# A decode pipeline of depth two on GpSimd, with transposes, weight merges and the token scatter of the first half done in another way

## The edit

On GpSimd every buffer of the decode is doubled (three for the picked values): the indices of the next tile are loaded while a tile is decoded, the comparison for value j+1 is issued ahead of the addition of value j, and an instruction waits only for the one whose data it needs. The scatters move into tile 6, before its addition 10, and the gathers into tile 11, before its addition 4.
In layer 0's attention the probabilities are first divided by their sums in place (one head on ScalarE, the other on VectorE), and then turned by true transposes; the diagonal matrices go. The merges are done in an order in which four consecutive ones use four different 32-row blocks of TensorE, where before 12 in a row used the same one. Some tiles share memory (the router's scores with the experts' hidden tiles, a result buffer with a LoRA operand). Of the diff, with lines that only move memory or rename a buffer's place left out:

```diff
@@ -40,10 +40,11 @@
 CHUNKS = [slice(n, min(n + 512, TAIL)) for n in range(0, TAIL, 512)]
 WPARTS = DC + GROUP // P
 TOPK = 2
+MERGES = [(2 * (n % 4) + (n // 4) % 2, n // 8) for n in range(E * WPARTS)]
 SLOTS = (T * TOPK + E * (P - 1)) // P
 YB = 4
-MOE_BELOW = 70144
-XT_BELOW = 73216
+MOE_BELOW = 64000
+XT_BELOW = 71680
 LUT = 16
 
 H1 = 16
...
@@ -109,9 +110,9 @@
         count = sb(ctx, "count", [P, SLOTS], F32)
 
         lut = sb(ctx, "lut", [P, LUT], F32)
-        ix = sb(ctx, "ix", [P, D], I32)
-        pick = sb(ctx, "pick", [P, 2, D], F32)
-        dec = sb(ctx, "dec", [P, D], F32)
+        ix = sb(ctx, "ix", [P, 2, D], I32)
+        pick = sb(ctx, "pick", [P, 3, D], F32)
+        dec = sb(ctx, "dec", [P, 2, D], F32)
 
         PS = ctx.enter_context(nc.psum_tensor("PS", [P, 8, 512], F32))
 
...
@@ -134,22 +134,24 @@
             gB = sb(s, "gB", [R, E], F32)
             gW = sb(s, "gW", [P, DC, E], F32)
             gF = sb(s, "gF", [P, DC, E], F32)
-            rt = sb(s, "rt", [P, 6, NT, E], F32)
+            routes = sb(s, "routes", [P, 9, NT, E], F32)
+            rt, ahead = routes[:, 0:6], routes[:, 6:9]
             rm = sb(s, "rm", [P, 4, NT], F32)
             rev = sb(s, "rev", [P, NT, E], F32)
-            ahead = sb(s, "ahead", [P, 3, NT, E], F32)
             tiles = sb(s, "tiles", [P, 3, E], F32)
             tiles_i = sb(s, "tiles_i", [P, E], I32)
             past = sb(s, "past", [P, SLOTS, E], F32)
             owner = sb(s, "owner", [P, SLOTS], F32)
             owner_i = sb(s, "owner_i", [P, SLOTS], I32)
-            sg0 = sb(s, "sg0", [P, 2, GROUP], F32)
+            over = routes[:].rearrange("p a t e -> p (a t e)")
+            sg0 = over[:, 0:2 * GROUP].rearrange("p (a n) -> p a n", a=2)
             hf = sb(s, "hf", [P, 2, GROUP], F32)
             gA = hf[0:R].rearrange("p a n -> p (a n)")
-            hT = sb(s, "hT", [P, 2, GROUP // P, P], F32)
-            ys = sb(s, "ys", [P, 2, D], F32)
+            hT = over[:, 2 * GROUP:4 * GROUP].rearrange("p (a c n) -> p a c n", a=2, c=GROUP // P)
+            ys1 = sb(s, "ys1", [P, D], F32)
             lA = sb(s, "lA", [E * R, D + GROUP], F32)
             lB = sb(s, "lB", [E * R, 2, 2, D], F32)
+            ys = (lA[:, 0:D], ys1[:])
         with ExitStack() as s:
             s.enter_context(nc.sbuf_tensor("below_WM", [P, MOE_BELOW // 4], F32))
             WM = sb(s, "WM", [P, E, WPARTS, D], F32)
...
@@ -228,11 +229,11 @@
         S = {n: sem(n) for n in (
             "x_in0 x_in1 x_in2 x_in3 gam_in lut_in kv_in0 kv_in1 kv_in2 ident "
             "dve_own pool_own sqrt_in sqrt_done "
-            "q_ready s_ready nmax_ready exp_done r_ready rdg_ready pt_done pt_a pt_b pv0_done o0_used stats0 "
+            "q_ready s_ready nmax_ready exp_done r_ready p_ready0 p_ready1 pt_done pt_a pt_b pv0_done o0_used stats0 "
             "xn_ready xt_done xt_out router_in gW_ready gmerge lg_done rt_e rexp chosen counted slots_ready owners_ready "
             "zero_ready zeroed lora_in w_in merge_done merged x_sorted xs_in0 xs_in1 xs_turned xT_ready g_done silu_done h_ready "
             "h_turned hT_ready y_done y_out y_saved0 y_saved1 yg_in0 yg_in1 yg_in2 yg_in3 combined "
-            "w1l_saved w1_in w1_hi w1_ready g1_done silu1_done u1_used h1_hi h1_ready y1_done y1_added "
+            "w1_in w1_hi w1_ready g1_done silu1_done u1_used h1_hi h1_ready y1_done y1_added "
             "xn1_ready xt1_done xt1_hi xt1_lo "
             "bias_in wk_in wv_in wkv_hi wkv_ready c_in0 c_in1 c_hi c_ready kv_done kv_used kp_ready kt_done kt_out kt_saved0 kt_saved1 "
             "vmx_ready vt_done vdg_ready svb_done v_ready "
...
@@ -354,7 +355,7 @@
                 if j + 2 < SLOTS:
                     slots_in(j + 2)
                 sp.wait_ge(S["y_out"], j + 1)
-                sp.dma_start(ys_d[j * P:(j + 1) * P], ys[:, j % 2]).then_inc(S[f"y_saved{j % 2}"], 16)
+                sp.dma_start(ys_d[j * P:(j + 1) * P], ys[j % 2]).then_inc(S[f"y_saved{j % 2}"], 16)
             for par in range(2):
                 sp.wait_ge(S[f"y_saved{par}"], 16 * ((SLOTS + 1 - par) // 2))
 
...
@@ -429,14 +430,16 @@
                 if n is not None:
                     sp.wait_ge(S["w1_ready"], n)
                     sp.sem_inc(S["sp_passed"], 1)
-                sp.wait_ge(S["w1_saved"], 16 * WPARTS * g + 16 * WPARTS)
+                for par in range(2):
+                    sp.wait_ge(S[f"w1_saved{par}"], 8 * WPARTS * g + 8 * WPARTS)
                 sp.dma_start(WR[:], w1_d[bass.ds(g, 1)].rearrange("o p c n -> p (o c) n")).then_inc(S["w1_in"], 16)
 
             group_in(0, None)
             with sp.Fori(1, NG1 - 1) as g:
                 group_in(g, g)
             sp.wait_ge(S["w1_ready"], NG1 - 1)
-            sp.wait_ge(S["w1l_saved"], 16 * len(CHUNKS))
+            for par in range(2):
+                sp.wait_ge(S[f"w1_saved{par}"], 8 * WPARTS * (NG1 - 1) + 16 * ((len(CHUNKS) + 1 - par) // 2))
             for half in range(2):
                 sp.dma_start(WR[:, 0:DC, half * GROUP:half * GROUP + LAST],
                              w1l_d[:, 0:TAIL - D].rearrange("p (c a n) -> p c a n", c=DC, a=2)[:, :, half]).then_inc(S["w1_in"], 16)
...
@@ -461,37 +464,51 @@
                            allow_small_or_imprecise_dtypes=True).then_inc(S["ident"], 1)
             gp.dma_start(lut[:], a["lut"].partition_broadcast(P)).then_inc(S["lut_in"], 16)
             gp.wait_ge(S["lut_in"], 16)
-            ch = Chain(gp, S["pool_own"], passed=S["gp_passed"])
-            per = 2 * LUT - 1
-
-            def look_up(k, n):
-
-                gp.wait_ge(S["ix_in"], 16 * k + 16)
-                gp.sem_inc(S["gp_passed"], 1)
-                ch.enter(4 + per * k)
-                for j in range(LUT):
-                    dst = dec[:, 0:n] if j == 0 else pick[:, j % 2, 0:n]
-                    ch.link(nc.gpsimd.tensor_scalar(dst, ix[:, 0:n], float(j), lut[:, j:j + 1], ALU.is_equal, ALU.mult))
-                    if j:
-                        ch.link(nc.gpsimd.tensor_tensor(dec[:, 0:n], dec[:, 0:n], pick[:, j % 2, 0:n], ALU.add))
-
-            def decode(g, c, first, k):
-
-                gp.dma_start(ix[:], a["idx"][bass.ds(g, 1), :, c].rearrange("o p n -> p (o n)")).then_inc(S["ix_in"], 16)
-                if not first:
-                    gp.wait_ge(S["w1_saved"], 16 * k)
-                look_up(k, D)
-                gp.dma_start(w1_d[bass.ds(g, 1), :, c].rearrange("o p n -> p (o n)"), dec[:]).then_inc(S["w1_saved"], 16)
-
-            def decode_tail(i, cols):
-                k, n = (NG1 - 1) * WPARTS + i, cols.stop - cols.start
-                gp.dma_start(ix[:, 0:n], a["idx_tail"][:, cols]).then_inc(S["ix_in"], 16)
-                if i == 0:
-                    gp.wait_ge(S["w1_saved"], 16 * k)
-                else:
-                    gp.wait_ge(S["w1l_saved"], 16 * i)
-                look_up(k, n)
-                gp.dma_start(w1l_d[:, cols], dec[:, 0:n]).then_inc(S["w1l_saved"], 16)
+            per, full = 2 * LUT - 1, (NG1 - 1) * WPARTS
+
+            def columns(k):
+                return D if k < full else CHUNKS[k - full].stop - CHUNKS[k - full].start
+
+            def indices_in(k):
+                if k >= full + len(CHUNKS):
+                    return
+                if k >= 2:
+                    gp.wait_ge(S["pool_own"], 4 + per * (k - 1))
+                src = a["idx"][k // WPARTS, :, k % WPARTS] if k < full else a["idx_tail"][:, CHUNKS[k - full]]
+                gp.dma_start(ix[:, k % 2, 0:columns(k)], src).then_inc(S[f"ix_in{k % 2}"], 16)
+
+            def weights_free(k):
+                if k >= 2:
+                    gp.wait_ge(S[f"w1_saved{k % 2}"], 16 * (k // 2))
+
+            def decode(k, between=None):
+
+                base, n = 4 + per * k, columns(k)
+                here, value = ix[:, k % 2, 0:n], dec[:, k % 2, 0:n]
+
+                def chosen(j, dst):
+                    return nc.gpsimd.tensor_scalar(dst, here, float(j), lut[:, j:j + 1], ALU.is_equal, ALU.mult)
+
+                if k == 0:
+                    indices_in(0)
+                indices_in(k + 1)
+                gp.wait_ge(S[f"ix_in{k % 2}"], 16 * (k // 2) + 16)
+                weights_free(k)
+                chosen(0, value).then_inc(S["pool_own"], 1)
+                gp.wait_ge(S["pool_own"], base)
+                chosen(1, pick[:, 1, 0:n]).then_inc(S["pool_own"], 1)
+                for j in range(1, LUT):
+                    if between and j == between[0]:
+                        between[1]()
+                    if j + 1 < LUT:
+                        if j >= 2:
+                            gp.wait_ge(S["pool_own"], base + 2 * j - 2)
+                        chosen(j + 1, pick[:, (j + 1) % 3, 0:n]).then_inc(S["pool_own"], 1)
+                    gp.wait_ge(S["pool_own"], base + 2 * j)
+                    nc.gpsimd.tensor_tensor(value, value, pick[:, j % 3, 0:n], ALU.add).then_inc(S["pool_own"], 1)
```

(52 more changed lines are left out.)

## The computation

```python
def reference(x, ctx_2048, ...):
    # layer 0: 8-head cross attention over channels (x: 4 x 512 x 512, ctx_2048: 4 x 512 x 512, q/k/v of 64 x 512 a head)
    def _L0_xattn_ref(q, k, v, gamma):
        ...
        qk = jnp.einsum('bhdq,bhdl->bhql', qh, kh) * scale
        sm = jax.nn.softmax(qk, axis=-1)
        ret = jnp.einsum('bhql,bhdl->bhdq', sm, vh)
        ...
    # layer 0: mixture of 8 experts, the best 2 of each token, LoRA of rank 16 on every weight
    def _L0_ffn_ref(x, gate_weight, ...):
        ...
        routing_weights, selected = jax.lax.top_k(probs, TOP_K)
        ...
        gup = jnp.einsum('th,eho->teo', xf, gate_up_proj)
        gup = gup + SCALING * jnp.einsum('ter,eor->teo', jnp.einsum('th,erh->ter', xf, gup_lora_A), gup_lora_B)
        gates, h = jnp.split(gup, 2, axis=-1)
        h = jax.nn.silu(gates) * h
        out = jnp.einsum('tei,eih->teh', h, down_proj)
        out = out + SCALING * jnp.einsum('ter,ehr->teh', jnp.einsum('tei,eri->ter', h, down_lora_A), down_lora_B)
        out_sel = jnp.take_along_axis(out, selected[:, :, None], axis=1)
        y = jnp.einsum('tkh,tk->th', out_sel, routing_weights)
        ...
    # layer 1: 16-head attention over all 2048 tokens, q, k, v and the probabilities rounded to 8 bits
    def _L1_xattn_ref(x, cond, Wq, bq, Wkv, bkv, Wp, bp):
        ...
        attn = jnp.einsum('bhqd,bhkd->bhqk', q, k)
        attn = jax.nn.softmax(attn.astype(jnp.float32), axis=-1)
        attn = _fq_unsigned(attn, axis=-1)
        out = jnp.einsum('bhqk,bhkd->bhqd', attn, v)
        ...
    # layer 1: gated MLP (1376 wide) whose weights are indices into a table of 16 values
    def _L1_ffn_ref(x, lut, gate_idx, up_idx, down_idx):
        def _ghost_linear(x, idx, lut):
            w = lut[idx]
            return jnp.einsum('bsh,oh->bso', x, w)
        gate = _ghost_linear(x, gate_idx, lut)
        up = _ghost_linear(x, up_idx, lut)
        h = jax.nn.silu(gate) * up
        return _ghost_linear(h, down_idx, lut)
    x = x + _L0_xattn_ref(_layernorm(x, axis=-1), ctx_2048, ctx_2048, L0_xattn_gamma)
    x = x + _L0_ffn_ref(_layernorm(x, axis=-1), ...)
    x = x + _L1_xattn_ref(_layernorm(x, axis=-1), ctx_2048, ...)
    x = x + _L1_ffn_ref(_layernorm(x, axis=-1), ...)
    return x
```

## Baseline

| what | value |
|---|---|
| median of 3 runs | 2311.36 us (2311.03 to 2313.59) |
| the profiled execution's own time | 2308.32 us |
| its span | 2306.8 us |
| mean granted TensorE clock | 0.913 |
| TensorE busy | 1928.9 us (84%) |
| VectorE busy | 1608.9 us (70%) |
| ScalarE busy | 1061.4 us (46%) |
| GpSimd busy | 1808.0 us (78%) |
| chain that ended last | VectorE 41%, TensorE 19%, GpSimd 0% |

### Profiler output for the unedited kernel

One profiled execution on the slowest core, in us unless ns is written; L12 is line 12 of the kernel. 1 busy time (PEld: TensorE's weight loads), 2 busy tenths in 40 slices (PEclk: granted clock), 3 DMA queues, 4 the chain that ended last, 5 costly groups with the idle time before them and its releaser, 6 DMA issues.

```text
span 2306.8 us, 40844 instructions
## 1 busy us (share of the span) xinstructions
PE 1928.9 (84%) x14598; PEld 1298.0 (56%) x14598; DVE 1608.9 (70%) x2831; ACT 1061.4 (46%) x1622; POOL 1808.0 (78%) x1167
## 2 busy tenths in 40 slices
PE   5999979799995446465888888888888899999997
PEld 3555573344444335343566656555665667777775
DVE  6877745222227899898999999999999684343333
ACT  3444420011112111113999999999999622111120
POOL 6877788788888588888888888888788888888700
PEclk9999955699997767677999999999999899999998
DMA  3443410422224622102001100110011010101001
GB/s 105 135 152 119 147 36 35 148 95 92 91 83 130 167 58 59 44 25 55 27 27 41 30 18 27 41 30 27 28 41 41 11 36 11 37 28 37 10 12 73
DMA packets 91129, 138.86 MB, mean 60 GB/s; under 512 B 42720, under 2 KB 44784, under 8 KB 90176
## 3 DMA queue, kind: packets, MB, share of 16 engines
q1 hardware_dynamic: 80576, 102.57, 14.4%
q0 software_dynamic: 10368, 33.83, 4.6%
HBM read 84.34 MB, written 49.94 MB: 58 GB/s over the span
## 4 chain that ended last, share of the span: by engine, by line
DVE 41%; PE 19%; issue 3%; ACT 1%; DMA 0%; DVEq 0%; POOL 0%; SPq 0%; ACTq 0%
DVE sc L1581 26%; PE PS L273 6%; PE PS L275 6%; PE PS L274 6%; DVE pt L1594 2%; DVE ki L1422 1%; DVE ksc L1417 1%; DVE kf L1433 1%; DVE vii L1498 1%; DVE HL L1266 1%; DVE ksc L1418 1%; DVE ksc L1421 1%; PE PS L855 1%; DVE kd L1441 1%; PE PS L844 1%
## 5 line engine op out<-in xcount | busy, mean ns | idle before, releaser
L474 POOL TENSOR_SCALAR pick<-ix,lut 128x512 f32<-128x512 int32 (+1 forms) x495 | 996.1, 2012 | 104.0 <-POOL dec L476 97.3
L476 POOL TENSOR_TENSOR dec<-dec,pick 128x512 f32<-128x512 f32 (+1 forms) x495 | 638.2, 1289 | 91.9 <-POOL pick L474 91.9
L1581 DVE TENSOR_SCALAR_CACHE_REDUCE sc<-PS,nsq 128x1024 f32<-128x1024 f32 x512 | 634.7, 1277 | 4.3 <-PE PS L844 3.8
L1089 ACT ACTIVATE ei<-sc,nb 128x2048 int16<-128x2048 f32 x256 | 523.5, 2045 | 15.9 <-DVE nb L1586 14.2
L844 PE MATMUL PS<-KS,QS 96*128 96x512 bf16 x1024 | 312.6, 388 | 84.8 <-DVE sc L1581 65.4
L855 PEld LDWEIGHTS PS<-idb,ei 128*128 128x128 bf16 x4096 | 245.3, 98 | 103.2 <-ACT ei L1089 42.4
L855 PE MATMUL PS<-idb,ei 128*128 128x128 bf16 x4096 | 274.9, 220 | 17.3 <-ACT pt L1097 15.7
L1097 ACT COPY pt<-PS 128x512 int32<-128x512 int32 x448 | 250.3, 621 | 1.0 <-PE PS L855 1.0
L868 PEld LDWEIGHTS PS<-VK,pt 128*128 128x128 f16 x4096 | 140.3, 96 | 60.2 <-issue 0.4
L972 ACT COPY xT<-PS 128x512 f32<-128x512 f32 x39 | 22.8, 586 | 302.8 <-PE PS L696 302.8
L474 POOL TENSOR_SCALAR dec<-ix,lut 128x512 f32<-128x512 int32 (+1 forms) x33 | 67.7, 2052 | 115.8 <-DMA ix<-in_idx 101.9
(11 more groups left out here) (213 smaller groups left out, 3183.8 us busy)
## 6 DMA issues: line engine op xcount, KB each, us to landing
xs_scratch<-WM SPq DMA_DIRECT2D x39, 256.0 KB, 3.7
xs<-xs_scratch SPq DMA_DIRECT2D x39, 256.0 KB, 2.8
ys_scratch<-ys SPq DMA_DIRECT2D x39, 256.0 KB, 2.0
WM<-in_gup SPq DMA_DIRECT2D x8, 1024.0 KB, 7.2
ix<-in_idx POOLq DMA_DIRECT2D x30, 256.0 KB, 3.3
w_scratch<-dec POOLq DMA_DIRECT2D x30, 256.0 KB, 2.4
WR<-w_scratch SPq DMA_DIRECT2D x5, 1536.0 KB, 6.4
kt_scratch<-kts SPq DMA_DIRECT2D x48, 128.0 KB, 2.1
```

Source lines behind the costliest of these rows:

```text
L474: ch.link(nc.gpsimd.tensor_scalar(dst, ix[:, 0:n], float(j), lut[:, j:j + 1], ALU.is_equal, ALU.mult))
L476: ch.link(nc.gpsimd.tensor_tensor(dec[:, 0:n], dec[:, 0:n], pick[:, j % 2, 0:n], ALU.add))
L1089: nc.scalar.activation(ei[:, k % 2], sc[:, k % 4], ACT.Exp, bias=nb[:, k % 4:k % 4 + 1], scale=-1.0, accum_out=es[:, par, q:q + 1]).then_i ...
L1581: nc.vector.tensor_scalar(sc[:, k % 4, half * 1024:(half + 1) * 1024], score_slot(half), nsq[:, par, q:q + 1], FMAX, ALU.mult, ALU.min, ac ...
```

## Forecast, written ahead of the run

Layer 0's attention was taken as bound by TensorE, and the experts' start as set by the scatters. Sum: 2311 - 36.5 (scatters) - 5 (attention) + 3 (projections) - 2 (MLP) = about 2271 us, range 2244 to 2300.

## Timing with the edit

Change in run time: -2.2%.

The changed kernel took 2260.31 us (median of six runs, 2249.12 to 2263.65) against 2309.41 us before: a ratio of 0.9782, 95% interval 0.9766 to 0.9797, so 2.0% to 2.3% shorter. The execution that the profiler took lasted 2250.95 us and is one of the two shortest of the six; the other four lie at 2260 to 2264 us.

What follows compares the result with a forecast made beforehand.

Steps and rivals of the forecast that it cites:

- The attention of layer 0, counted as 5 us: Layer 0's attention: TensorE's step falls to 3.6 us, but ScalarE's loop takes 4.3 us, so the stage gains only 5 us.
- the four ScalarE passes at 0.69 us each: Layer 0's attention loop: copy, two exponentials and scaling between sets of transposes, at the exponential's 0.69 us each, 2.76 us.
- 1.54 us were counted: Layer 0's attention loop: eight transposes at 1.34 us and some 0.2 us of hand-overs, added to ScalarE's passes.
- 4.32 us a step: Layer 0's attention before the change: TensorE's matmuls of 133.5 + 74.7 + 68.2 us over 64 steps, taken as the bound.
- The scatters 36.5 us earlier against the slots: At the sort: GpSimd, without its waits, reaches the new place before the slots are known; scatters begin 36.5 us earlier.
- The merges at 31 us, done before the scatters: Before layer 0's experts: 48 merges take about 31 us from 357 us, ending near 388 us before the scatters land.
- The 2.56 us for four: Merges before layer 0's experts: four leave in 2.56 us where the 32-row block changes, the basis for all 48.
- A denser GpSimd costs VectorE 3 us in the projections: Projections: a denser GpSimd disturbs VectorE's work a little, adding 3 us by the author's own estimate.
- 2 us back in the MLP: MLP: the denser GpSimd ends earlier there, which gives some 2 us back.

## Afterwards

### Why the prediction was right on the time, and where its terms missed

The time, 2260 us against a forecast of 2271 us, and the main cause were right: the experts of layer 0 start 55.4 us earlier (383.6 us instead of 439.0 us), because GpSimd's scatters of the tokens to their experts start 55.3 us earlier and the merges of the LoRA products into the expert weights are done before these have landed. From the first scatter to the experts' first transpose it takes 44.7 to 45.0 us in the kernel before, in the changed one and in every variant in which the scatters came last; in the two in which the merges came last, the transpose follows 1.0 us behind them. Neither half does much alone: with the new turning of the probabilities alone the slots (each token's place among the experts' inputs) were known 17.5 us earlier and the kernel gained 4 us, with the new place of the scatters alone the scatters came 21.0 us earlier and it gained 7 us. With the merges alone put back the experts started 22.1 us later and the kernel took 2281.6 us.

That the total came so near is in part luck. The forecast counted a saving of 40 us; 49 us was measured. The attention and the slots together gave 14 us that it had not counted, and the medians show only 9 us of them. In the profiled execution the kernel keeps the 55 us of the experts' start; four of the six executions are some 10 us longer than that one, and where they lose it was not profiled.

- **The attention of layer 0, counted as 5 us: missed, it gave 13.5 us.** The term was mis-sized. The mechanism, a loop through ScalarE, is there: a step took 4.05 us before, with TensorE busy for all of each 40 us stretch from 60 to 220 us, and takes 3.73 us now, with TensorE waiting for the scaling. Over the steady steps this makes 17 us, of which the first six steps, slower than before, take 4 us back. One turn of the loop in the timeline of the changed kernel (start us, us), from one set of transposes to the next:

```profile
263.27 1.09 PE L568 MATMUL PS<-idf,pr 128*128 128x128 f32 x8 [0.57 <-ACT pr L953]
...
264.40 0.58 ACT L960 COPY PT<-PS 128x512 f32<-128x512 f32 x1 [1.18 <-PE PS L568]
...
264.88 0.69 ACT L947 ACTIVATE pr<-PS,nmx 128x512 f32<-128x512 f32 x1
...
265.55 0.69 ACT L947 ACTIVATE pr<-PS,nmx 128x512 f32<-128x512 f32 x1
...
266.21 0.73 ACT L953 ACTIVATE pr<-pr,rsm 128x512 f32<-128x512 f32 x1
...
267.00 1.09 PE L568 MATMUL PS<-idf,pr 128*128 128x128 f32 x8 [0.57 <-ACT pr L953]
```

  The prediction added the four ScalarE passes at 0.69 us each, their length; but from start to start they are 0.48, 0.67, 0.66 and 0.79 us apart, since a pass starts before the one in front has ended. The eight transposes and the hand-over take 264.40 - 263.27 = 1.13 us, where 1.54 us were counted. The base was off as well: 4.32 us a step was the sum of the busy times of three groups of matmuls, which overlap in part, over the whole stage with its start, and the steady step took 4.05 us.
- **The scatters 36.5 us earlier against the slots: right, the reason only half.** They now follow the slots by 0.3 us. The prediction put this down to the waits that the decode lost, and gave the new place no price of its own. Of the 36.5 us, the place inside the sixth tile brings 21.0 us with the old decode (measured alone); the other 15.5 us need a faster decode, and with the slots now known at 338.4 us GpSimd had to be there 34.5 us sooner than the 373.0 us of the place alone. With each instruction waiting for the one before it and each tile for its indices, GpSimd came to its place at 357.6 us; only with the indices loaded ahead and depth two was it there at 331.1 us, before the slots at 338.4 us. Of these 26 us, 22 us are waiting at the beginning of five tiles, for their indices and for the store of the tile before; depth two takes 0.02 us off the 0.09 us between two instructions, some 3 us over the 169 of that stretch (an estimate from these two).
- **The slots: 5.6 us more came between the attention's end and the slots.** This was not in the sum. 4.1 us of them lie between the router's logits and the slots (19.4 us before, 15.3 us now), where VectorE does short operations that GpSimd's instructions hold up, and GpSimd now stands still from 331.1 us on. The variants bear this out: the same stretch took 17.8 to 20.1 us in the three in which GpSimd decoded through it, 15.2 to 15.3 us in the two in which it stood still in the second half, and 14.1 us in the one in which it stood still throughout (there the old turning made the slots come late).
- **The merges at 31 us, done before the scatters: right.** They took 372.2 - 338.3 = 33.9 us. The 2.56 us for four, from which the 31 us were counted, were VectorE's time for four that lay ready; they leave a little more slowly. The Trainium skill, page "TensorE: Matmul & The Clock Gate", section "Part 3: Packing small matmuls — row/col tiling", says that matmuls of 32 rows that use different row groups run at the same time. The trace agrees: four merges leave every 2.85 us, where one left every 1.71 us at the same granted clock (0.50, 1.2 GHz), and VectorE's 2.49 us for the four now nearly fills that.
- **A denser GpSimd costs VectorE 3 us in the projections: missed.** The 3 us were worked out from no row. The price of the decode there is far larger, and it was there before too: with five of GpSimd's tiles cut to 8 of their 512 columns and the next one held back, so that it was busy for 114 us instead of 256 us, the later projections (from the combining to layer 1's first scores) took 217 us instead of 268 us and the whole kernel 2194 us. What the change adds to that price is uneven. GpSimd now stands still during the first projections (between the experts' last result and the combining of the results), 8.2 us until the last result is stored and then 63.8 us until the combining frees buffers for its gathers, and they got 7.3 us shorter (82.6 to 75.3 us): what VectorE's instructions take there beyond the shortest of their kind fell from 10 us to nothing. The later ones took 268.0 us in the profiled execution of the changed kernel, 268.2 us before, 281 us in two variants with the same dense decode, and 260 us with each GpSimd instruction waiting for the one before it.
- **2 us back in the MLP: not seen.** It took 401.7 us before and 404.0 us after, at a granted TensorE clock of 0.98 and 0.96.

So the answer to where the decode's gain went: GpSimd finished 187 us earlier (its last store is issued at 2001.6 us instead of 2188.8 us), which is on no path, and a decode of one instruction after another made a kernel of the same time (2252 us, 0.9775 of the time before where the changed kernel has 0.9782). So the earlier start of the experts is not worth its full length: what the decode gained before them, 18.8 us, went again behind them. 7.6 us of that lie in the later projections, where VectorE was held up for 67 us, against 59 us beside the decode of one instruction after another. 4.1 us lie in the first projections and 5.0 us in the MLP, both at a lower granted clock (0.82 against 0.86, and 0.96 against 0.98); why the clock was lower is open. That the difference between the runs near 2250 us and those near 2262 us is the same 268 or 281 us of the projections fits in size, but no execution of the changed kernel with 281 us was profiled; this stays open.

### What to carry to other kernels

When a stage starts at the latest of several things, price each part of a change by what it does to that latest one; here the new turning gave 4 us alone, and the experts' start moved by 21 to 22 us when it or the merge order was taken out of the whole. Then look at what the earlier start is worth behind it: of these, the kernel's time showed 9 us for the turning and 21 us for the merge order. Count a loop through an engine by the distance from start to start of its instructions, not by their lengths. A helper engine that is on no path still costs: look for VectorE operations whose mean length is above that of the same shape elsewhere, and let the helper work while VectorE reads PSUM or waits.

### What the runs showed of the hardware

GpSimd's additions (two SBUF operands) hold up VectorE's operations with two SBUF operands, and its scalings and casts from SBUF to SBUF, until they end; its comparisons (one SBUF tile) do so during parts of their length. In the timeline of the changed kernel (start us, us):

```profile
324.14 2.00 POOL L490 TENSOR_SCALAR pick<-ix,lut 128x512 f32<-128x512 int32 x1
...
325.22 0.29 DVE L1316 TENSOR_TENSOR routes<-routes,rev 128x128 f32<-128x128 f32 x1
...
327.70 2.00 POOL L490 TENSOR_SCALAR pick<-ix,lut 128x512 f32<-128x512 int32 x1
327.78 0.74 DVE L1316 TENSOR_TENSOR routes<-routes,rev 128x128 f32<-128x128 f32 x1
...
329.77 1.35 POOL L508 TENSOR_TENSOR dec<-dec,pick 128x512 f32<-128x512 f32 x1
329.92 1.24 DVE L1327 TENSOR_TENSOR wk<-rm 128x16 f32<-128x16 f32 x1
...
331.19 0.18 DVE L1328 TENSOR_TENSOR wk<-rm 128x16 f32<-128x16 f32 x1
```

The same VectorE product of two tiles took 0.29 us when it was issued 1.08 us into a GpSimd comparison, and 0.74 us when it was issued 0.08 us into the next. A much smaller one, issued 0.15 us into an addition, took 1.24 us and ended at 331.16 us, when the addition ended at 331.12 us; the next like it, with GpSimd still, took 0.18 us. A scaling of 128x16 takes 440 ns on average in the later projections of the changed kernel and 194 ns with GpSimd's work cut there, a cast of 128x512 to bf16 771 ns and 543 ns. Not held up are VectorE's operations that read PSUM (684 ns and 685 ns with much and with little work on GpSimd) and its reductions, SBUF tiles included (686 ns in both). The Trainium skill, page "SBUF — State Buffer", section "SBUF: two separate sides", says that GpSimd and VectorE share a pair of ports as an exclusive lock, held for a whole instruction, and names any GpSimd instruction as a holder. The trace agrees for additions; for comparisons it agrees that they hold, and differs on the whole instruction, as the product issued in the middle of one ran at full speed.

Over the later projections of layer 1, VectorE's instructions took 67 us more than the shortest of their kind, 41 us of it beside additions and 26 us beside comparisons; with GpSimd busy for 114 us instead of 256 us it was 10 us, and the stage took 217 us instead of 268 us. How the two engines' instructions fall against each other counts too: the same VectorE instructions lost 59 us beside a decode of one instruction after another and 76 us beside the dense one with the merges in the old order, and the stage took 260 us and 281 us.

Between two GpSimd instructions that wait for each other lie 0.09 us, at depth two 0.07 us, and 0.20 us in the old chain, which counted a second semaphore up after each. That this count makes the 0.1 us is read from the code of the two chains; it was not tried by itself, and they differ in their buffers too.
